# Second attention's scores computed for halves of 64 queries on quarters of the array

## The diff under test

The mask and the scores of a pair are computed in another order and shape. The scores are computed first, as four products: for each half of 64 queries and each of the two heads, 64 queries against the 320 keys that their windows can reach, on a quarter of the array (64 rows by 64 columns). The mask is then added to the result by four products of a 64x64 identity, each over the two groups of 64 columns (128 columns together) at the ends of those 320; between them the mask is zero. The 64 columns that a half doesn't compute keep -1e30: in the first two pairs of the first chunk, the mask is written over all 384 columns of the banks before the scores, as in the kernel before, and nothing else writes those columns later. "mx" and "ex" read 384 columns as in the kernel before.

```diff
--- before.py
+++ after.py
@@ -410,6 +410,10 @@
             return bview(TY3, 65536 + (t % 2) * 2064, 1032).rearrange("p (c x) -> p c x", x=129)
         XR = bview(TY3, 69664, D)
         BAND = bview(TY3, 71712, 384)
+
+        def EDGES(hh):
+
+            return bview(TY3, 71712 + 128 * hh, 512).rearrange("p (x c) -> p x c", c=256)[64 * hh:64 * hh + 64, :, 0:64]
         MU = fview(TY3, 72480, 16)
 
         def DEN(t, a, n):
@@ -1298,11 +1302,26 @@
                     p, = k
                     if 8 * t_ + p >= 2:
                         t.wait_ge(*at("ex", t_ if p > 1 else t_ - 1, (p - 2) % 8))
-                    for hh in (0, 1):
-                        t.matmul(PB(2 * (p % 2) + hh, 0, 384), IDB, BAND, start=True, stop=False)
-                    for hh in (0, 1):
-                        op = t.matmul(PB(2 * (p % 2) + hh, 0, 384), Q1(p, 128 * t_, 128, 64 * hh, 64),
-                                      K1(128 * t_, 384, 64 * hh, 64), start=False, stop=True, tile_position=(64 * hh, 0))
+
+
+                    whole = t_ == 0 and p < 2
+                    if whole:
+                        for hh in (0, 1):
+                            t.matmul(PB(2 * p + hh, 0, 384), IDB, BAND, start=True, stop=False, skip_group_check=True)
+                    for hf in (0, 1):
+                        for hh in (0, 1):
+                            op = t.matmul(PB(2 * (p % 2) + hh, 64 * hf, 320)[64 * hf:64 * hf + 64, :],
+                                          Q1(p, 128 * t_ + 64 * hf, 64, 64 * hh, 64),
+                                          K1(128 * t_ + 64 * hf, 320, 64 * hh, 64), start=not whole, stop=whole,
+                                          tile_position=(64 * hh, 64 * hf), skip_group_check=True)
+                    if not whole:
+                        for hf in (0, 1):
+                            for hh in (0, 1):
+                                op = t.matmul(PB(2 * (p % 2) + hh, 0, 512)[:, 64 * hf:64 * hf + 320].rearrange(
+                                                  "p (x c) -> p x c", c=64)[64 * hf:64 * hf + 64, 0:5:4, :],
+                                              IDB[64 * hh:64 * hh + 64, 64 * hh:64 * hh + 64], EDGES(hh),
+                                              start=False, stop=True, tile_position=(64 * hh, 64 * hf),
+                                              skip_group_check=True)
                     op.then_inc(*up("s1", t_, p))
                 elif name == "tp":
                     p, = k
```

## The program it belongs to

```python
kp = jnp.pad(k, ((0, 0), (0, 0), (HALF, HALF), (0, 0)))      # HALF = 128, WINDOW = 256
idx = jnp.arange(s)[:, None] + jnp.arange(WINDOW)[None, :]
k_win = kp[:, :, idx]
scores = jnp.einsum('bgrsd,bgswd->bgrsw', qg, k_win)
probs = jax.nn.softmax(scores, axis=-1)
out = jnp.einsum('bgrsw,bgswd->bgrsd', probs, v_win)
```

## Baseline

| what | value |
|---|---|
| time, median of 3 (lowest to highest) | 2068.86 us (2068.02 to 2069.53) |
| the profiled execution's own time | 2080.28 us |
| its span on the slowest core | 2078.7 us |
| PE busy | 1885.3 us (91%) |
| DVE busy | 1055.7 us (51%) |
| ACT busy | 1618.4 us (78%) |
| POOL busy | 406.1 us (20%) |
| chain that ended last, by engine | ACT 41%, PE 38%, issue 13%, DVE 5% |
| mask product, line 1302, 272 matmuls | 69.9 us busy, 341 ns each |
| score product, line 1304, 272 matmuls | 47.4 us busy, 345 ns each |
| maximum over the scores, line 1059, 136 instructions | 129.6 us busy, 953 ns each |
| exponential of the scores, line 767, 272 instructions | 156.7 us busy, 589 ns each |

### Profiler output for the unedited kernel

How to read it: one execution, slowest core, us unless ns; L and a number is a source line. 1 busy time by engine, 2 the same in 40 slices (tenths; PEclk the granted TensorE clock), 3 DMA queues, 4 the chain that set the end, 5 groups by cost and what they waited for, 6 DMA issues and landing times.

```text
span 2078.7 us, 42483 instructions; the slowest of 8 cores (2059.2 to 2078.7 us)
## 1 busy us (share of the span) xinstructions
PE 1885.3 (91%) x14482; PEld 826.5 (40%) x14482; DVE 1055.7 (51%) x1568; ACT 1618.4 (78%) x2212; POOL 406.1 (20%) x271
## 2 busy tenths in 40 slices
PE   5999998888888989989899899899888899999996
PEld 2444445333232333323233332333446455665553
DVE  6556552576141336422536223544581667777773
ACT  2344339999999999999999999999324767777772
POOL 3000000000001000200000100001010366666665
PEclk9999999999999999999999999999988789999998
DMA  7323301100401010110100204004704201111111
GB/s 102 82 56 67 49 23 48 40 24 21 150 6 59 6 44 21 36 59 6 44 21 19 77 1 92 3 32 107 150 14 77 60 22 43 52 43 42 46 39 41
DMA packets 59727, 99.94 MB, mean 48 GB/s; under 512 B 21489, under 2 KB 42097, under 8 KB 58114
## 3 DMA queue, kind: packets, MB, share of 16 engines
q1 hardware_dynamic: 37010, 66.72, 9.9%
q0 software_dynamic: 22512, 30.51, 8.6%
HBM read 88.86 MB, written 22.02 MB: 53 GB/s over the span
## 4 chain that ended last, share of the span: by engine, by line
ACT 41%; PE 38%; issue 13%; DVE 5%; ACTq 1%; POOL 1%; DMA 1%; DVEq 0%; POOLq 0%
ACT TE L752 40%; PE PALL L1151 13%; PE PALL L1291 9%; PE PALL L1258 3%; PE PALL L1358 3%; PE PALL L1313 3%; PE PALL L1302 2%; PE PALL L1304 2%; PE PALL L1207 1%; PE PALL L1323 1%; ACTq L751 1%; PE PALL L1338 1%; DVE TY L1031 1%; DMA TE<-KW 1%; DVE TX L868 0%
## 5 line engine op out<-in xcount | busy, mean ns | idle before, releaser
L752 ACT ACTIVATE TE<-PALL,BIASB 128x1024 bf16<-128x1024 f32 x1088 | 1132.3, 1114 | 21.9 <-PE PALL L1164 11.8
L1164 PE MATMUL PALL<-TE,TY 64*128 64x512 bf16 (+1 forms) x2560 | 425.6, 351 | 117.3 <-ACT TE L752 116.0
L1180 PE MATMUL PALL<-TE,TY 128*64 128x512 bf16 (+1 forms) x2560 | 339.0, 357 | 0.7 <-ACT TE L752 0.7
L1164 PEld LDWEIGHTS PALL<-TE,TY 64*128 64x128 bf16 x2560 | 123.1, 93 | 513.2 <-issue 511.8
L1189 PE MATMUL PALL<-TE,TY 128*64 128x512 bf16 x2176 | 325.7, 379 | 0.0
L1024 DVE COPY TY<-PALL 128x512 f32<-128x512 f32 (+1 forms) x40 | 24.5, 611 | 345.5 <-PE PALL L1189 345.5
L767 ACT ACTIVATE TY<-PALL,SMALL 128x384 bf16<-128x384 f32 x272 | 156.7, 589 | 33.0 <-DVE SMALL L1059 31.3
L699 ACT ACTIVATE TX<-PALL,BIASB 128x512 f32<-128x512 f32 (+1 forms) x104 | 66.3, 660 | 141.5 <-PE PALL L1151 141.4
L607 POOL TENSOR_TENSOR TX<-TX 128x1024 f32<-128x1024 f32 x17 | 40.0, 2353 | 656.2 <-DVE TY L950 656.2
L1059 DVE TENSOR_REDUCE SMALL<-PALL 128x2 f32<-128x768 f32 x136 | 129.6, 953 | 71.4 <-PE PALL L1304 68.6
L1189 PEld LDWEIGHTS PALL<-TE,TY 128*64 128x64 bf16 x2176 | 120.4, 110 | 107.3 <-issue 7.3
(11 more groups left out here) (134 smaller groups left out, 2330.7 us busy)
## 6 DMA issues: line engine op xcount, KB each, us to landing
TE<-WOD SPq DMA_DIRECT2D x5, 2048.0 KB, 7.9
TX<-XST SPq DMA_DIRECT2D x17, 512.0 KB, 3.9
TY<-Y2SP POOLq DMA_DIRECT2D x17, 512.0 KB, 3.5
YOUT<-TY SPq DMA_DIRECT2D x17, 512.0 KB, 2.7
TE<-FWD SPq DMA_DIRECT2D x4, 2048.0 KB, 7.8
Y2SP<-TY SPq DMA_DIRECT2D x17, 256.0 KB, 2.0
TE<-XF POOLq DMA_DIRECT2D x8, 512.0 KB, 8.2
TY<-XF POOLq DMA_DIRECT2D x8, 512.0 KB, 7.9
```

Source lines behind the costliest of these rows:

```text
L752: s.activation(EXPS(m), PB(2 * (m % 2), 0, 1024), AF.Exp, bias=BIASB[:, 63:64], scale=0.125).then_inc(*up("exp", m))
L1164: op = t.matmul(PB(2 * (m % 2) + hh, x * w, w), KB(c, (s * k + x) * 128, 128, 64 * hh, 64), QB(c, 0, w, 64 * hh, 64), start=True, stop=Tru ...
L1180: t.matmul(PB(6, 0, w)[64 * hh:64 * hh + 64, :], VB((s + d) * k + x, (2 * c + hh) * 64, 64), EXPS(m + d)[:, hh * 512 + x * w:hh * 512 + x ...
```

## Measured

Faster: a run takes 0.63% less time than it did.

The changed kernel takes 2055.07 us (median; its four undisturbed runs lie between 2053.59 and 2057.54), the kernel before 2068.44 us (2066.83 to 2069.53). The ratio is 0.9937 with a 95% interval of 0.9920 to 0.9954: 13.4 us faster.

The account below looks back on a forecast made before the run. The prediction took TensorE, 99% busy in the second layer, as the bound: pairs of 0.44 us in place of 0.60 save 22 us over 136 pairs, less 3 us for waits, leaving 19: 2050 us, 2037 to 2064 in 8 cases of 10.

Parts of the forecast that it names:

- What bounds the stage: Second layer: TensorE bounds it, busy for 99.28 of 100 us, against VectorE 76.62 and ScalarE 77.43.
- What a pair saves: TensorE's mask and scores of a pair: 0.44 us in place of 0.60, so 136 pairs save 22 us.
- the second pair of quarters: Score products on TensorE: two more products beyond one 320-column pass and 0.11 us, some 0.03 us each.
- a step of 0.034 us: TensorE's spacing of small products, 0.81/24 us; four mask products cost at least four of these, 0.13 us.
- quarters might run one after the other: TensorE's pairs: if only those sharing rows do, 8 us saved; if all eight, 0.78 us a pair, 24 us more.
- What the waits take back: TensorE's fixed order, laid out for longer pairs: 3 us of the 22 us saving lost to waits, 19 remain.

## Looking back

### Why the prediction was right in its direction, and where its sum went wrong

**The outcome.** Faster was forecast, with 2050 us and a range of 2037 to 2064. The kernel went from 2068.4 to 2055.1 us (ratio 0.9937, 0.9920 to 0.9954). The main cause is that the mask is no longer written over 384 columns for every pair: TensorE, which was busy for 99.3 of 100 us in the second layer, needs 0.32 us for a pair instead of 0.60. With the full mask put back and the quartered scores kept, the kernel took as long as before (2068.4 us, ratio 1.0001, 0.9990 to 1.0012).

**What bounds the stage: right.** I took TensorE, at 99% of the time, for what bounds the second layer. In the kernel before, the view of waits has none of TensorE's between 1700 and 1990 us, and a cut of its work there reached the end in part.

**What a pair saves: the terms were mis-sized.** I had 0.31 us for the four quarter score products and 0.13 for the four mask products, 0.44 together and 22 us saved. Measured in the chain of waits: 0.26 and 0.06, together 0.32, and 136 x 0.28 = 38 us saved. I had charged the second pair of quarters 0.03 us each and every mask product a step of 0.034 us, as if they queued up behind the rest; most of this overlaps. By start times the eight products follow each other in 0.04 us each, 0.32 us for all, so the step was right and charging it on top of a full pass was the error. That quarters might run one after the other (8 us saved, or 24 us lost) didn't happen.

**What the waits take back: the step that failed.** I allowed 3 us for waits of the fixed order. About 25 were lost: 38 us saved, and 13 us less from the first to the last scores of the second layer. By pairs, a chunk should have gone from 24.9 to 22.7 us and went to 24.0. The changed kernel without the four mask products (0.06 us of each pair) kept its 24.0 us a chunk and took 2054.2 and 2054.9 us, so TensorE's work is not what holds it there. That the total lay near the forecast is luck, two errors of opposite sign: 16 us too little saved and 22 us too little lost.

**Where the 25 us are.** Some 17 of them lie in chunks 5 to 16 (12 times 1.4 us), in short waits on all three other engines, which the order hid while pairs were longer. The last feed-forward product follows the one whose result it needs (relu on ScalarE, squares on GpSimd between) by two pairs and three groups of transposes; that filling shrank by 2 x 0.28 us, and the product now waits up to 0.9 us for the squares. Others wait for VectorE's normalizations and for ScalarE's sigmoid part, 0.2 to 0.4 us each in a chunk. When some go, others grow: with GpSimd's bias addition cut to 8 columns, transposes waited 0.4 us in each chunk for ScalarE's copy of those before them, 4.8 us of 290 in place of 0.3. VectorE's last scaling of a chunk, which ends only behind that addition, was my first suspect. With the addition cut a chunk took 23.75 us on average, but the kernel still 2052.9 and 2054.9 us. With the scaling moved out of the way by order alone it took 23.97 us a chunk and 2055.1 us. With VectorE's maxima taken over 128 keys in place of 384, it took 2048.4 us (2046.9 to 2050.0). That freed 22 of 100 us on VectorE, part of it by way of the scaling, which then started ahead of the addition. So about 7 us of the loss hang on VectorE's time in one way or the other.

**What stays open.** A chunk took 23.75 us with the short addition and 23.67 with the short maxima, against 22.7 that TensorE's work amounts to. The traces name ScalarE's copy of the transposes and its sigmoid part for a part of the waits that are left, and nobody for the rest. Neither was made shorter in a run, so this is read from waits and not shown. About 5 of the 25 us were lost in the first three chunks, where the granted clock was lower than before; how much of that is the clock and how much waits, no run separates. Whether an order laid out anew for pairs of 0.32 us would bring the 25 us back wasn't tried.

### What to carry to other kernels

An engine at 99% pays back a cut in full only down to the next limit, and in a fixed order that limit need not be the next engine's busy share (82% here, far from full) but can be the latency from one engine to the next and back, hidden by the filling that is being cut. Before counting a saving, list the dependent pieces of the bounding engine's order and what fills the distance between them: where the cut removes filling, count only what slack the chain through the others has. A mask is worth adding only where it isn't zero, and columns that no product writes can keep what was written there once. Small products on quarters of the array were cheap here: eight of them took 0.32 us, 0.04 us from start to start.

### What the runs showed of the hardware that was not expected

- Four products of 64x64 weights with 128 columns added 0.06 us to four with 320 columns on the same quarters; without them the next group started 0.27 us after the first of the scores, in place of 0.32.
- VectorE's last scaling of a chunk, 1024 float32 columns, took 0.80 us alone and up to 2.83 us beside GpSimd's addition of the same size. In the kernel before and in the changed one the addition always started first, and the scaling ended 0.55 us after it. With VectorE's maxima taken over 128 keys in place of 384 the scaling started 0.45 us ahead; then it took 1.05 us and the addition 2.81 in place of 2.35. In the kernel before the scaling took 1.76 to 2.24 us in most chunks without any effect on the end: with the addition cut to 8 columns, that kernel's ratio was 0.9996 (0.9983 to 1.0009).
- The granted clock of TensorE at the start of the second layer was lower in the changed kernel. Core 0 from 1590 to 1640 us, kernel before and changed kernel (us; busy time and number of instructions of PE, PEld, DVE, ACT and POOL; the mean granted clock; DMA share; GB/s):

```profile
1590.00:1640.00 50.00, 37.68 (x380) 21.69 (x377) 27.32 (x38) 35.45 (x99) 12.28 (x11) 0.87 0.37 75
...
1590.00:1640.00 50.00, 36.39 (x469) 24.69 (x468) 30.30 (x42) 34.47 (x98) 15.22 (x13) 0.73 0.34 75
```

It was 0.86 with the full mask put back, 0.69 with GpSimd's addition cut to 8 columns and 0.77 with the scaling moved. On all eight cores it lay between 0.69 and 0.78 in the changed kernel, and between 0.86 and 0.96 on the six cores of the kernel before whose mean clock was 0.99. In windows of 5 us core 0 of the changed kernel stood at 0.50, the lower level of 1.2 GHz, from 1600 to 1615 us and near it again from 1630 to 1640 us. TensorE was busy for 36 to 38 of the 50 us in each of these kernels. The first three chunks became about 1 us shorter on most cores where 22 shorter pairs should have given 6.
